# Own rows of x loaded item by item, one more slot, and more blocks held on chip

**Profile.** One profiled execution on the slowest core, in us unless ns is written; L12 is line 12 of the kernel. 1 busy time (PEld: TensorE's weight loads), 2 busy tenths in 40 slices (PEclk: granted clock), 3 DMA queues, 4 the chain that ended last, 5 costly groups with the idle time before them and its releaser, 6 DMA issues.

```text
span 945.4 us, 8695 instructions
## 1 busy us (share of the span) xinstructions
PE 821.1 (87%) x2760; PEld 506.2 (54%) x2760; DVE 635.0 (67%) x927; ACT 500.9 (53%) x606; POOL 101.7 (11%) x119
## 2 busy tenths in 40 slices
PE   0077797798798898989899999999999989999995
PEld 0032243243353463645565657677767767777774
DVE  0421521421554586676778898998989989999996
ACT  6353043043082382817162736378798837688872
POOL 2000000000000000001010000000010111335432
PEclk9999999999999999999999999999999999999998
DMA  8999999999999999999999999999999999997881
GB/s 359 421 420 419 420 419 420 420 418 421 419 420 418 421 419 420 419 419 419 419 418 420 411 421 400 419 381 419 420 382 420 420 402 419 412 420 281 358 307 44
DMA packets 56923, 375.96 MB, mean 398 GB/s; under 512 B 6448, under 2 KB 6448, under 8 KB 12592
## 3 DMA queue, kind: packets, MB, share of 16 engines
q1 hardware_dynamic: 56880, 375.42, 96.8%
HBM read 371.20 MB, written 4.19 MB: 397 GB/s over the span
## 4 chain that ended last, share of the span: by engine, by line
PE 47%; DMA 32%; DVE 15%; issue 3%; ACT 2%; SPq 1%; POOL 0%; POOLq 0%; DVEq 0%; ACTq 0%
DMA slot<-adj_dram 28%; PE prod L647 12%; PE resident L647 10%; DVE slot_r L746 9%; PE prod L660 6%; PE prod L662 5%; PE prod L664 5%; DMA slot<-flat_dram 3%; PE resident L660 3%; PE resident L662 3%; PE resident L664 3%; DVE slot L836 1%; ACT hi L971 1%; SPq L602 1%; DVE stats L842 1%
## 5 line engine op out<-in xcount | busy, mean ns | idle before, releaser
L971 ACT ACTIVATE hi<-slot 128x1024 fp32r<-128x1024 f32 x228 | 231.2, 1051 | 182.7 <-DMA slot<-adj_dram 164.3
L746 DVE TENSOR_TENSOR slot_r<-slot,hi 128x1024 fp32r<-128x1024 f32 x228 | 270.7, 1221 | 69.6 <-ACT hi L971 69.1
L978 ACT ACTIVATE slot<-slot 128x2048 f32<-128x2048 f32 (+3 forms) x124 | 178.0, 1436 | 195.6 <-DMA slot<-flat_dram 195.4
L647 PE MATMUL prod<-slot,y 128*128 128x512 f32 x540 | 245.8, 600 | 29.2 <-DMA slot<-adj_dram 25.6
L647 PEld LDWEIGHTS prod<-slot,y 128*128 128x128 f32 x540 | 101.6, 191 | 152.9 <-issue 146.1
L647 PE MATMUL resident<-slot,y 128*128 128x512 f32 x340 | 155.3, 597 | 25.1 <-DMA slot<-adj_dram 25.0
L754 DVE TENSOR_TENSOR acc<-acc,prod 128x512 f32<-128x512 f32 x150 | 100.7, 679 | 96.9 <-PE prod L647 94.9
L662 PE MATMUL prod<-slot_r,y_hi 128*128 128x512 f32 x354 | 139.4, 394 | 0.0
L660 PE MATMUL prod<-hi,y_hi 128*128 128x512 f32 x302 | 130.3, 432 | 3.2 <-DVE slot_r L746 2.0
L664 PE MATMUL prod<-hi,y_lo 128*128 128x512 f32 x302 | 118.1, 391 | 0.0
L647 PEld LDWEIGHTS resident<-slot,y 128*128 128x128 f32 x340 | 62.2, 190 | 101.0 <-issue 99.5
(11 more groups left out here) (93 smaller groups left out, 733.6 us busy)
## 6 DMA issues: line engine op xcount, KB each, us to landing
slot<-adj_dram SPq DMA_DIRECT2D x256, 1024.0 KB, 16.1
slot<-flat_dram SPq DMA_DIRECT2D x90, 1024.0 KB, 16.1
y<-x_dram SPq DMA_DIRECT2D x16, 256.0 KB, 7.8
slot<-x_dram SPq DMA_DIRECT2D x16, 256.0 KB, 10.6
out_dram<-slot SPq DMA_DIRECT2D x16, 256.0 KB, 7.4
lam_sb<-lam_dram SPq DMA_DIRECT2D x1, 0.5 KB, 2.9
```

The costliest lines, as they stand in the source:

```text
L647: mm = pe.matmul(bank(x), y[:, p, k * D:(k + 1) * D], slots[b.slot][:, k * W:(k + 1) * W], start=(begins and done == 1), stop=(last and do ...
L746: nc.vector.tensor_tensor(slots_r[b.slot][:, cols], slots[b.slot][:, cols], hi_part(n, F32), ALU.subtract).then_inc(lo_ready, 1)
L971: nc.scalar.activation(hi_part(n), slots[b.slot][:, h * HALF:(h + 1) * HALF], ACT.Copy).then_inc(hi_ready, 1)
L978: ins = nc.scalar.activation(part_of, part_of, ACT.Copy, accum_out=flat_sum[:, b.r, k, j:j + 1])
```

**Old kernel.**

- median of 3 runs: 947.39 us (947.25 to 947.39)
- the profiled execution: 947.15 us, span 945.4 us
- TensorE (PE) busy: 821.1 us, 87% of the span
- VectorE (DVE) busy: 635.0 us, 67%
- ScalarE (ACT) busy: 500.9 us, 53%
- DMA: 375.96 MB, mean 398 GB/s
- chain that ended last, by engine: PE 47%, DMA 32%, DVE 15%

**Reference program.**

```python
# x: 8192 x 128, adj: 8192 x 8192, all float32
def gnn(x, adj, lambda_):
    lambda_max = 1.0 + relu(lambda_)
    alpha = (2.0 * lambda_max - 2.0) / lambda_max
    beta = 2.0 / lambda_max
    Ak = alpha * I + beta * adj
    row_sum = Ak.sum(axis=1)
    d = row_sum ** -0.5              # 0 where infinite
    A = d[:, None] * Ak * d[None, :]
    return A @ x
out = layernorm(x + gnn(x, adj, lambda_), axis=-1)
```

**Patch.** One slot is added (19) and one `hi` buffer of half a slot is taken away (4). The limits of `choose` rise from 12 to 14 for steps up to 6 and from 10 to 11 after. The own rows of x, 16 loads of 256 KB, were issued together between the loads of step 14 and those of the last step, into four slots taken out of streaming from step 14 on; now each is issued behind the blocks of its item in the last step, and a slot is taken out for every fourth item. The estimate of times counts these loads. The small tables of the normalisation lie in `part`, and `flat_sum` has two rows of buffers in place of 16, cleared by VectorE after each use.

```diff
--- before.py
+++ after.py
@@ -16,22 +16,22 @@
 HALF = 2 * W
 EPS = 1e-5
 
-SLOTS = 18
+SLOTS = 19
 BAND = 3
-HELD_MAX = 10
-HELD_EARLY = 12
+HELD_MAX = 11
+HELD_EARLY = 14
 EARLY_TO = 6
 LEAD = 4
 BANKS = 3
 LAG = 2
-HI_BUFS = 5
+HI_BUFS = 4
 SPLIT_FROM = 3
-EPI_SLOTS = 4
 RESIDENT = 5
 TURN_LAG = 2
 STATS_LAG = 4
 NORM_LAG = 9
 LOAD_US = 2.49
+X_US = 0.62
 PLAIN_US = 1.73
 SPLIT_US = 1.41
 HI_US = 1.06
@@ -337,6 +337,7 @@
                         gather_to(e.g - LAG + 1)
                 elif st.t < last_t - 1 or kind not in DEFERRED:
                     chain(kind, e)
+            dma += X_US
         final = self.steps[-1]
         items = [e for _, e in final.order]
         blocks = [(e, b) for e, x in enumerate(items) for b in x.blocks]
@@ -345,6 +346,8 @@
             if b not in landed:
                 land(b)
             choose(b, final, items[e] if b is items[e].blocks[0] else None)
+            if b is items[e].blocks[-1]:
+                dma += X_US
             if q in FINAL_CHAIN:
                 chain(FINAL_CHAIN[q], last_t)
             if q == SCALES_AT:
@@ -380,19 +383,21 @@
         last = [None] * SLOTS
         rounds = [0] * SLOTS
         free = set(range(SLOTS))
-        self.epi = self.wide = self.y_late = None
+        self.wide = self.y_late = None
         wide = {b for st in self.steps if st.t >= WIDE_FROM for x in st.items for b in x.blocks}
-        late = {b for st in self.steps[-2:] for x in st.items for b in x.blocks}
+        self.epi, self.epi_before = [], []
+        opening = {x.blocks[0]: e for e, (_, x) in enumerate(self.steps[-1].order) if e % K == 0}
         y_late = {b for st in self.steps if st.t + 1 >= LATE_Y[0] for x in st.items for b in x.blocks}
 
         def freed(s):
             return self.release[last[s]] if last[s] else 0
 
         for b in self.loads:
-            if self.epi is None and b in late and b.sum_no is None:
-                self.epi = sorted(free, key=freed)[:EPI_SLOTS]
-                self.epi_before = [last[s] for s in self.epi]
-                free -= set(self.epi)
+            if b in opening:
+                s = min(free, key=freed)
+                self.epi.append(s)
+                self.epi_before.append(last[s])
+                free -= {s}
             if self.wide is None and b in wide:
                 self.wide = sorted(free, key=freed)[:WIDE_SLOTS]
                 self.wide_before = [last[s] for s in self.wide]
@@ -471,7 +476,7 @@
         coef = sb("coef", [P, 8])
         alpha, beta = coef[:, 4:5], coef[:, 3:4]
         rs = sb("rs", [P, 5, K])
-        flat_sum = sb("flat_sum", [P, NP, K, PARTS])
+        flat_sum = sb("flat_sum", [P, 2, K, PARTS])
         flat_all = sb("flat_all", [P, K])
         row_all = sb("row_all", [P, K])
         base = sb("base", [P, K])
@@ -479,10 +484,11 @@
         eps = sb("eps", [P, NP * K])
         nbr = sb("nbr", [P, NP * K])
         last_eps = sb("last_eps", [P, K])
-        stats = sb("stats", [P, 2, K, 6])
-        mv = sb("mv", [P, NP, K, 2])
-        rstd = sb("rstd", [P, NP, K])
-        shift = sb("shift", [P, NP, K])
+        n = NP * K
+        mv = part[:, :2 * n].rearrange("p (e k v) -> p e k v", k=K, v=2)
+        rstd = part[:, 2 * n:3 * n].rearrange("p (e k) -> p e k", k=K)
+        shift = part[:, 3 * n:4 * n].rearrange("p (e k) -> p e k", k=K)
+        stats = part[:, 4 * n:4 * n + 12 * K].rearrange("p (b k v) -> p b k v", b=2, k=K)
         var_eps = sb("var_eps", [P, K])
         nmean = sb("nmean", [P, K])
         with ExitStack() as early:
@@ -502,6 +508,7 @@
         pool_chain = sem("pool_chain")
         summed = sem("summed")
         flat_summed = sem("flat_summed")
+        flat_cleared = sem("flat_cleared")
         folded = sem("folded")
         row_summed = sem("row_summed")
         pow_asked = sem("pow_asked")
@@ -615,11 +622,10 @@
                         for b in e.blocks:
                             if b.sum_no is None:
                                 load(b)
+                        if st is final:
+                            load_own(n, e)
                     if n == 8 and 0 <= st.t < LAST:
                         load_x(st.t + 1)
-                if st.t == LAST - 1:
-                    for e, x in enumerate(final_items):
-                        load_own(e, x)
             for e, x in enumerate(final_items):
                 if e < LAST:
                     sp.wait_ge(normed, e + 1)
@@ -777,7 +783,8 @@
             def fold(r):
                 if flat_of[r]:
                     dve.wait_ge(flat_summed, flat_from[r] + flat_of[r])
-                    link(nc.vector.tensor_reduce(flat_all[:, :], flat_sum[:, r, :, :], AXIS.X, ALU.add))
+                    link(nc.vector.tensor_reduce(flat_all[:, :], flat_sum[:, r % 2, :, :], AXIS.X, ALU.add))
+                    nc.vector.memset(flat_sum[:, r % 2, :, :], 0.0).then_inc(flat_cleared, 1)
                     nc.vector.tensor_scalar(base[:, :], flat_all[:, :], beta, alpha, ALU.mult, ALU.add)
                 if held_sums[r]:
                     dve.wait_ge(summed, sums_to[r])
@@ -973,9 +980,11 @@
 
             def flat_sums(b):
                 wait_load(act, b)
+                if b.r >= 2:
+                    act.wait_ge(flat_cleared, b.r - 1)
                 for k, j, lo, hi_ in flat_parts(b.piece, flat_of[b.r]):
                     part_of = slots[b.slot][:, lo:hi_]
-                    ins = nc.scalar.activation(part_of, part_of, ACT.Copy, accum_out=flat_sum[:, b.r, k, j:j + 1])
+                    ins = nc.scalar.activation(part_of, part_of, ACT.Copy, accum_out=flat_sum[:, b.r % 2, k, j:j + 1])
                 ins.then_inc(flat_summed, 1)
 
             def stage(x):
```

**Effect.** New time over old: 0.9914, so faster.

The changed kernel takes 939.29 us (939.09 to 939.42 in 4 runs) against 947.32 us, 8.03 us less: a ratio of 0.9914, interval 0.9902 to 0.9926. Its profiled execution took 939.42 us, with a span of 937.3 us.

What follows compares the result with a forecast made beforehand. Transfers were taken to bind up to about 600 us, later TensorE, nearly always busy with one visible gap. Held blocks -4, own-row loads -3.5 and costs +1 sum to -6.5 us: 940.9 us, range 935.5 to 946.5.

Steps and rivals of the forecast that it cites:

- the held blocks: Steps of columns 6 and 7 and the last step: 49 blocks held where 46 were, three reloads saved, counted -4 us.
- the costs: Split buffers, streaming slots, block sums and clearing together: estimated 1 us on the path, against the gains.
- the two loads saved first: About 430 to 500 us, where transfers bind: two reloads saved, 2 x 2.50 = 5.0 us, counted as 4.
- the cap: From 450 us on: the 5.0 us saved counts only 4, as TensorE's remaining idle time is 2.56 + 1.67 us.
- the third load: Last step: the third reload saved falls where transfers have slack and counts nothing.
- Own-row loads: 750 to 800 us: spreading the 16 loads should close most of TensorE's 4.49 us gap, counted 3.5 us.
- One split buffer fewer: ScalarE and VectorE run less far ahead of TensorE, some halves turn plain; part of the 1 us of costs.
- The strongest way to the other side: Second half: with four split buffers TensorE waits or runs plain halves; 10 us lost, about 950 us; slower overall 0.16.
- Five streaming slots instead of six: Steps 3 and 4: may open small holes in the transfers; part of the 1 us of costs.
- the 11 more plain halves: With one split buffer fewer, some halves turn plain, no number given; part of the 1 us of costs.
- the three more block sums: On VectorE: six additions of 1.22 us, early and mostly hidden; part of the 1 us of costs.
- the clearing on VectorE: A clearing per row, with no size of its own; part of the 1 us of costs.

**Why the prediction was right, and where its terms were off.**

The forecast was 940.9 us, faster with a chance of 0.75; the kernel takes 939.29 us. Direction and size were right, and the largest term, the held blocks, was the main cause. That the sum came so close is in part luck: one term was 1.6 us too large, the costs were not found, and a gain that the forecast did not have stood beside them.

**Held blocks, forecast -4, measured -4.0 us: the main cause.** Three more blocks stay on chip, so three loads of 1 MB are saved. With the old limits put back and all else as changed, the kernel took 943.32 us. The argument was right in the main: from 450 to 550 us the transfers of the kernel before run at 419 and 416 GB/s while TensorE waits for them, and the two loads saved first fall there or just ahead. The scaling of y for row 9, without which that column's plain products can't begin, starts 4.85 us earlier (566.02 in place of 570.87). The forecast took the two transfers, 2 x 2.50 us, and capped them by TensorE's idle time there. But from the scaling for row 6 to that for row 13 only 2.60 of the 3.75 us gained are idle time; 1.15 us are work that TensorE no longer has, as the estimate of times, with fewer loads to count, has three more halves split there. So the cap gave the right size in part by luck. It was also right that the third load counts next to nothing, though not as said: what mattered was not its transfer. The product of that block moves from the last step, which gets 3.05 us shorter, to step 12, where the kernel then loses 2.7 us.

**Own-row loads, forecast -3.5, measured -1.9 us** (put back together in the changed kernel: 941.16 us) **or -2.5 us** (spread out alone in the kernel before: 944.76 us). The mechanism was right. All loads stand in one queue in program order. The 16 own-row loads, nine of which waited for their slots, 10.1 us in all, kept the block loads behind them from being issued for 18.35 us, and TensorE ran dry near 775 us. The size was read too greedily: the 4.49 us of idle time from 750 to 800 us were taken as one gap. The longest gap in it is 1.78 us, and that one is gone. With the loads spread, 1.90 us of idle time stay, and the chain through that stretch then runs over VectorE, which is busy 49.46 of the 50 us.

**Costs, forecast +1 us in all: the step that the runs did not bear out.** They were guessed as a lump; the parts that were looked at show no cost of that size, and the others were not measured.
- One split buffer fewer shows no cost: with four buffers in the kernel before, and their numbering carried on when the ring grows, it took 947.70 against 947.36 us, with up to 1.2 us more inside the interval. The strongest way to the other side, 10 us lost on four buffers, didn't happen. A plain switch to four in the kernel before does cost 3.9 us (951.13 against 947.23 us), but through a single collision, where the numbering of the buffers starts again and two successive halves get the same one. In the changed kernel 135 halves come before that point, the last of them took buffer 2, and the collision doesn't occur.
- Five streaming slots instead of six opened no holes: the transfers ran at 420 and 421 GB/s from 250 to 450 us, where they had 419.
- What the 11 more plain halves, the three more block sums and the clearing on VectorE cost on the path was not separated.

**What the forecast did not have: the place of the slots, -1.2 us.** The smaller tables and buffers moved all slots, from 224 to 160 bytes past a multiple of 256 in each partition. With 64 unused bytes that restore the old remainder the changed kernel took 940.53 us.

Held blocks 4.0, own-row loads 1.9 and the place of the slots 1.2 us, each undone by itself in the changed kernel, make 7.1 of the 8.0 us. The rest, 0.9 us, was not separated. The additional slot, the estimate that now counts the own-row loads, and interplay of the parts are candidates; none was run alone. The 4.0 us of the held blocks were measured with 19 slots only.

**What to carry to other kernels.**

Price a saved transfer by the idle time of the engine that waits for it in that very stretch, and look as well at what work the earlier data let that engine save. Check the price by an instruction that runs once per step. A window's idle time is not one gap: list the gaps before pricing one cause with all of it. Small loads that can wait for a slot don't belong together ahead of the loads that the next step needs, when one in-order queue carries both. When a ring of buffers grows on the way, go on counting where it stood, and don't read the cost of a smaller ring from one run that may hold such a collision.

**What the runs showed of the hardware.**

Where a slot begins in its partition changes the speed of its loads: with a remainder of 160 bytes to a multiple of 256 the mean packet of 8 KB took 314.3 ns, with 224 bytes 315.1 ns, in two kernels that differ by 64 unused bytes alone, and the kernel takes 1.24 us less with 160 (939.29 against 940.53 us).

The Trainium skill, DMA: Bandwidth & Descriptors, section "How a descriptor splits into AXI transactions", says that a descriptor which doesn't start on a multiple of 256 bytes begins with a transaction at the boundary below, and that the bytes fetched ahead of its start go unused but still cost beats (of 32 bytes). It speaks of reading; here the slots are written, so that this rule is the cause is not shown. An estimate that carries the rule over gives 8 + 31 x 8 + 5 = 261 beats for 8 KB with remainder 160 and 263 with 224, 0.8% more. The trace agrees in direction, with 0.3% more; slots that begin on a multiple of 256 bytes were not run.
